# A transformer tower on one core: an earlier query store, a joined first addition, and fillings left out

### What is the reference?

```python
h = concat(token_table[x], cat_table[x])             # (1, 2048, 256)
z = layernorm(h)
q, k, v = z @ Wq, z @ Wk, z @ Wv                     # 16 heads of 64
q, k = rmsnorm(q), rmsnorm(k)
gate = softplus(einsum('bthd,hd->bht', k, u_n) / 8)
bias = where(causal, -dist * omega_eff * gate, -inf)
attn = softmax(einsum('bihd,bjhd->bhij', q, k) / 8 + bias)
h = h + (attn @ v) @ Wproj
h = h + ffn(layernorm(h))
```

### What was edited?

Three things change. The store of the staged queries of two tiles is issued ahead of the store of the value tile, not behind it; that of the keys stays behind. The first addition of each query block, which copied the tile of step 0 into acc by multiplying it with ones, goes; the addition of step 1 reads the ring tiles of steps 0 and 1 and writes their sum. In block 0, where step 1 starts 128 queries later, those 128 columns are still copied. And the tile carry, 32 of whose columns were filled with zeros for each pair and never read, goes.

```diff
-        carry = sb("carry", [P, NMAX], F32, att)
...
+        def adds_at(s_):
+
+            b, j = STEPS[s_]
+            return 0 if j == 0 else 2 if (b, j) == (0, 1) else 1
+
         def added(iv, k, hd):
 
             par, s_ = divmod(k, NSTEP)
-            same = [x for x in range(NSTEP) if on_pool(x, hd) == on_pool(s_, hd)]
+            if STEPS[s_][1] == 0:
+                s_ += 1
+            same = [(x, adds_at(x)) for x in range(NSTEP) if on_pool(x, hd) == on_pool(s_, hd)]
             s = sums[1] if hd == 1 else sums_pool_a if on_pool(s_, hd) else sums[0]
-            return s, iv * (2 * len(same)) + (len(same) * par + same.index(s_) + 1)
+            return s, (2 * iv + par) * sum(n for _, n in same) + sum(n for x, n in same if x <= s_)
 
         def add_up(e, eng, iv, k, hd):
 
             par, s_ = divmod(k, NSTEP)
             b, j = STEPS[s_]
+            if j == 0:
+                return
...
-            if j == 0:
-
+            if j == 1:
+
+                first = PB[:, (2 * k - 2 + hd) % P_RING, :]
+                s = added(iv, k, hd)[0]
                 if not (iv == 0 and par == 0 and b < 2):
                     e.wait_ge(misc_done, sums_done(iv, par, b - 2) if b >= 2 else sums_done(iv, par - 1, b + 2))
-
-                eng.tensor_tensor(dst, src, ones[:, 0:1].broadcast_to([P, BLK]), ALU.mult).then_inc(added(iv, k, hd)[0], 1)
+                if c0:
+                    eng.tensor_tensor(acc[:, b % 2, hd, 0:c0], first[:, 0:c0], ones[:, 0:1].broadcast_to([P, c0]), ALU.mult).then_inc(s, 1)
+                eng.tensor_tensor(dst, first[:, c0:], src, ALU.add).then_inc(s, 1)
             else:
                 e.wait_ge(*added(iv, k - 1, hd))
                 eng.tensor_tensor(dst, dst, src, ALU.add).then_inc(added(iv, k, hd)[0], 1)
...
             def store(t, r, n):
-                at_least(e, v_copied, t + 1)
-                e.dma_start(v_d[bass.ds(t * P, P), :], VS[:, r, :]).then_inc(v_stored[r], 16)
-                if r == 0 and not (t == 0):
-                    stage(n - 1)
-
-            def stage(n):
+                staged = r == 0 and t > 0
+                if staged:
+                    stage_q(n - 1)
+                e.wait_ge(v_copied, t + 1)
+                e.dma_start(v_d[P * t:P * (t + 1), :], VS[:, r, :]).then_inc(v_stored[r], 16)
+                if staged:
+                    stage_k(n - 1)
+
+            def stage_q(n):
                 e.wait_ge(stq_filled, n * 4 + 4)
                 e.dma_start(qT_d[:, :, bass.ds(n * (2 * P), 2 * P)].rearrange("h r t -> r h t"), STQ[:, :, :]).then_inc(q_stored, 16)
+
+            def stage_k(n):
                 e.wait_ge(stk_filled, n * 4 + 4)
                 e.dma_start(kT_d[:, :, bass.ds(n * (2 * P), 2 * P)].rearrange("h r t -> r h t"), STK[:, :, :]).then_inc(k_stored, 16)
 
             tiles(store)
-            stage(NT // 2 - 1)
+            stage_q(NT // 2 - 1)
+            stage_k(NT // 2 - 1)
...
                 if c == b:
-                    v.memset(carry[:, m:m + 1], 0.0)
                 to, src = mxp[:, r, b, 2 * qt + hd, c:c + 1], mx_bank(m)[:, 0:n]
```

More of the change, by code:

```diff
@@ L1402, in max_read @@
                 e.wait_ge(mx_done, count)
-                if c == b:
-                    v.memset(carry[:, m:m + 1], 0.0)
                 to, src = mxp[:, r, b, 2 * qt + hd, c:c + 1], mx_bank(m)[:, 0:n]
```

### Where does the old version spend its time?

One profiled execution on the slowest core, in us unless ns is written; L12 is line 12 of the kernel. 1 busy time (PEld: TensorE's weight loads), 2 busy tenths in 40 slices (PEclk: granted clock), 3 DMA queues, 4 the chain that ended last, 5 costly groups with the idle time before them and its releaser, 6 DMA issues.

```text
span 1077.7 us, 21443 instructions
## 1 busy us (share of the span) xinstructions
PE 977.3 (91%) x7705; PEld 582.3 (54%) x7705; DVE 894.0 (83%) x1992; ACT 669.7 (62%) x1139; POOL 629.8 (58%) x541
## 2 busy tenths in 40 slices
PE   2899999917799999999999999999999999898996
PEld 2677777711354454444444454444444445796664
DVE  6788888858589889889889889989989987586798
ACT  4577766720466666666666566666666667556784
POOL 6778894310575675676675675676576587302343
PEclk9899999955799999999999999999999999899997
DMA  4244454455202402401401401501501200100002
GB/s 160 74 147 128 132 162 150 149 147 140 51 16 60 106 16 60 105 16 59 107 16 52 114 16 46 120 16 41 124 16 40 75 2 2 23 2 1 1 1 78
DMA packets 89553, 74.63 MB, mean 69 GB/s; under 512 B 7218, under 2 KB 84808, under 8 KB 89448
## 3 DMA queue, kind: packets, MB, share of 16 engines
q1 hardware_dynamic: 87336, 69.07, 23.1%
q0 software_dynamic: 1536, 2.11, 0.9%
q10 hardware_dynamic: 576, 2.10, 0.5%
HBM read 46.64 MB, written 27.61 MB: 69 GB/s over the span
## 4 chain that ended last, share of the span: by engine, by line
PE 54%; DVE 17%; issue 13%; POOL 9%; ACT 4%; DMA 2%; SPq 0%; DVEq 0%; POOLq 0%; ACTq 0%
PE PS L1058 17%; PE PS L1040 10%; PE PS L1091 8%; PE PS L1096 8%; PE PS L1141 4%; DVE mxp L1411 4%; DVE acc L423 3%; PE PS L1070 3%; POOL KT L642 2%; POOL E L584 2%; PE PS L1169 2%; POOL KW L637 1%; POOL E L577 1%; DMA qT_d<-STQ 1%; POOL E L578 1%
## 5 line engine op out<-in xcount | busy, mean ns | idle before, releaser
L834 ACT ACTIVATE PB<-PS,bts 128x512 f32<-128x512 f32 (+3 forms) x640 | 382.3, 622 | 179.8 <-PE PS L1096 164.6
L423 POOL TENSOR_TENSOR acc<-acc,PB 128x512 f32<-128x512 f32 (+3 forms) x344 | 389.1, 1143 | 156.6 <-ACT PB L834 149.9
L1411 DVE TENSOR_REDUCE mxp<-PS 128x1 f32<-128x512 f32 x384 | 256.7, 684 | 81.1 <-PE PS L1040 80.5
L1058 PE MATMUL PS<-PB,V 128*64 128x512 f32 (+3 forms) x1280 | 287.6, 528 | 0.0
L1040 PE MATMUL PS<-A,BM 128*64 128x512 f16 (+3 forms) x1280 | 233.2, 364 | 28.5 <-DMA BM<-qT_d 11.1
L1091 PE MATMUL PS<-B,A 128*64 128x512 f16 (+3 forms) x1280 | 228.0, 349 | 4.5 <-DMA B<-mrow 4.1
L1096 PE MATMUL PS<-B,A 128*64 128x512 f16 (+3 forms) x1280 | 227.7, 349 | 0.0
L423 DVE TENSOR_TENSOR acc<-acc,PB 128x512 f32<-128x512 f32 (+3 forms) x232 | 187.0, 806 | 6.1 <-ACT PB L834 5.7
L1408 DVE CUSTOM_DVE_ANT_0 PS<-PS,mask_m 128x128 f32<-128x128 f32 (+3 forms) x256 | 124.3, 494 | 8.1 <-issue 8.1
L1091 PEld LDWEIGHTS PS<-B,A 128*64 128x64 f16 x1280 | 76.2, 110 | 97.2 <-issue 57.8
L1040 PEld LDWEIGHTS PS<-A,BM 128*64 128x64 f16 x1280 | 74.0, 111 | 94.0 <-DVE mxp L1411 28.7
(11 more groups left out here) (204 smaller groups left out, 1409.0 us busy)
## 6 DMA issues: line engine op xcount, KB each, us to landing
v_d<-VS SPq DMA_DIRECT2D x16, 512.0 KB, 2.6
qT_d<-STQ SPq DMA_DIRECT2D x8, 1024.0 KB, 6.2
kT_d<-STK SPq DMA_DIRECT2D x8, 1024.0 KB, 9.5
B<-qT_d SPq DMA_DIRECT2D x32, 256.0 KB, 4.8
A<-kT_d SPq DMA_DIRECT2D x32, 256.0 KB, 2.8
V<-v_d SPq DMA_DIRECT2D x32, 256.0 KB, 3.8
A<-kT_d SPq DMA_DIRECT2D x8, 512.0 KB
BM<-qT_d SPq DMA_DIRECT2D x32, 128.0 KB, 5.3
```

The lines of the kernel that those rows point to most:

```text
L423: eng.tensor_tensor(dst, dst, src, ALU.add).then_inc(added(iv, k, hd)[0], 1)
L834: a.activation(PB[:, unit % P_RING, c0:], s_bank(unit)[:, c0:], ACT.Exp, bias=bts[:, par, hd, s_:s_ + 1], scale=0.125).then_inc(exp_done, 1)
L1058: last = pe.matmul(o_bank(b)[rows, c0:], V[:, j, rows], PB[:, (2 * k + hd) % P_RING, c0:], start=j == 0, stop=j == block_tiles(b) - 1)
L1411: v.tensor_reduce(to, src, AX.X, ALU.max).then_inc(mx_read, 1)
```

### How long did it take before?

| what | value |
|---|---|
| median of 3 runs | 1078.47 us (1078.32 to 1079.31) |
| profiled execution, its own time | 1079.48 us |
| its span in the trace | 1077.7 us |
| busy share of the span: TensorE, VectorE, ScalarE, GpSimd | 91%, 83%, 62%, 58% |
| share of the chain that ended last: TensorE, VectorE, "issue", GpSimd | 54%, 17%, 13%, 9% |
| mean granted TensorE clock | 0.958 |

### Did it help?

Faster: a run takes 1.5% less time than it did.

The changed kernel takes 1062.0 us (1061.6 to 1062.74), the kernel before 1078.89 us in the same comparison: a ratio of 0.9845, interval 0.9833 to 0.9857, or about 17 us less. The forecast was 1066.5 us, with a range of 1060 to 1074.

What follows compares the result with a forecast made beforehand. TensorE was taken as the bound, busy 113.16 of 120 us in projection and 589.78 of 600 in attention, with VectorE its near rival. Gains of 4.5 + 6 + 1.2, about 12 of 1078.5 us, gave 1066.5 us, range 1060 to 1074.

Steps and rivals of the forecast that it cites:

- two larger terms: Projection stage: 4.5 us gained by the earlier query store; attention stage: 6 us gained by work removed from VectorE.
- a third: Maxima ahead of the first pair: 1.2 us gained by dropping about 21 fillings.
- the attention stage gives 6 us, capped at 10.2 us by TensorE's idle time in 600 us: Attention: removed VectorE work counts only where TensorE waits; 6 us gained, at most 10.2 us, TensorE busy 589.78 of 600.
- some 34 us leave VectorE: Attention: VectorE loses 256 fillings, 15 us, and 24 first copies, 21 us, less eight short copies for block 0.
- 1.2 us from 21 fillings ahead of the first pair: The 40 maxima ahead of the first pair: VectorE alone sets the pace, so dropping about 21 fillings gains 1.2 us.
- 4.5 us from the earlier query store: Projection: earlier store removes most of ScalarE's 11.2 us and TensorE's 4.2 us of waits; 4.5 us gained, at most 6.8.
- The way to the other side: Attention: exponentials, then TensorE, wait 0.5 us per block for the held ring tile; 10 us more, 1089 us; slower given 0.05.

### Why the prediction held, and what in it did not

The forecast of 1066.5 us was on the right side and in its range, 4.5 us above the 1062.0 us measured. Its two larger terms named the right stages and were both too small; a third does not exist; and the account of VectorE behind the second was wrong. That the sum came so near is in part luck, as the 6 us for attention was a guess below a cap that does not hold, drawn from a total that did not leave VectorE.

**The main cause: row maxima on VectorE, which TensorE waits for, came late at the start of each head pair, because VectorE operations ahead of them were lengthened by GpSimd operations at the same moment.** Of the 16.7 us that the trace lost, 10.8 us were gained at the starts of pairs, most of them by this; 6.0 us were gained in the projection stage, by the earlier query store. The period of a pair fell from 81.47 to 80.07 us, and all of it between the third output of a pair and three steps into the next. Two operations account for it. The first copy of block 0 took 1.38 us beside a GpSimd addition (686 ns where none ran beside it), ahead of a masked maximum that TensorE waited 0.54 us for. The scaling of eight columns took 0.68 us beside GpSimd's first copies in block 1 (0.17 us where none ran), ahead of a maximum that TensorE waited 0.65 us for (0.40 us after). Joining the additions in block 0 alone gave 0.89 us per pair, joining them in the other blocks alone 0.50 us, together 1.39 of the 1.40 us. Block 1 was not run by itself; that the 0.50 us are the scaling's follows from its fall by 0.51 us, with the intervals of blocks 2 and 3 unchanged.

**That it is the collision and not only VectorE's removed work** was shown by joining block 0's addition on GpSimd alone: VectorE's instructions stayed as they were, its copy fell from 1.38 to 0.78 us, the period by the same 0.60 us, and the kernel took 5.4 us less. So the collision is worth at least 0.60 of block 0's 0.89 us; the other 0.29 us came only where the copy itself no longer stood ahead of the maximum. The Trainium skill says in "SBUF — State Buffer", section "Who interferes with whom", that a VectorE instruction with two SBUF inputs contends with a GpSimd one that reads SBUF, that tensor_scalar can enter modes that contend too, and that whichever comes second waits out the other. By that rule the copy, which multiplies by ones from SBUF, belongs to the kind that contends, and the scaling, a tensor_scalar, can belong to it; the trace agrees, with 1.38 against 0.69 us and 0.68 against 0.17 us, and with GpSimd's 1.45 against 1.00 us where it came second.

**Step "the attention stage gives 6 us, capped at 10.2 us by TensorE's idle time in 600 us": too small, and the cap was none.** The stage gave 10.8 us of 653. TensorE's idle time there fell from 16.9 to 10.1 us (653.20 less 636.30, and 642.40 less 632.34), 6.8 us; the other 4.0 us came out of its busy time, with the same number of matmuls of the same mean duration (383 ns). Their records overlap, and less so where one is held back, so that part of a wait counts as busy: TensorE's busy time was no lower bound for the stage.

**Step "some 34 us leave VectorE": wrong.** Its busy time fell by 7.6 us in all. The 15 us of fillings ran inside the mask operations they stood by: leaving them out alone gave 1078.42 us, a ratio of 0.9997. Of the 21.8 us of copies, 5.3 us were waits for GpSimd (24 copies at the 0.686 us of one alone are 16.5 us), and part of such waiting moved to other operations: in the kernel after the joined additions of 512 columns take 1170 ns on the mean (in block 2 all but one about 1.76 us, beside a GpSimd addition, in block 3 about 0.7 us) and those of 384 columns 1084 ns. By shape, all additions and copies of VectorE together fell only from 208.8 to 204.2 us. The gain did not hang on this total: of VectorE's removed time only that ahead of a maximum that TensorE was about to wait for counted.

**Step "1.2 us from 21 fillings ahead of the first pair": not there.** That stretch took 34.7 us before and 34.6 after, and with the fillings alone left out 34.4. Fillings cost nothing there, and VectorE did not set the pace alone: it waited up to 0.46 us for TensorE ahead of maxima, with the granted clock at 0.50, the 1.2 GHz level, behind a wait of 11.1 us for a query load.

**Step "4.5 us from the earlier query store": the mechanism was right, the size somewhat low.** The projection stage ended 6.0 us earlier in the trace (4 to 6 us, as its end varies between 234.2 and 236.5 us in kernels that leave it alone); the store order alone gave 5.4 us. ScalarE had waited 11.2 us for the store to free its tile, and none of that was left. GpSimd's wait for the normalised keys, the other candidate for the stage's pace, shrank with it from 39.3 to 33.4 us.

**The way to the other side, exponentials that wait once per block for a ring tile held one step longer, did not occur.** After the change the list of waits puts 4.6 us in six places (370 to 930 us) down to the short copy that goes with the joined addition of block 0. These are the pauses of 0.77 us ahead of block 0's last exponentials, and they were there before, put down to TensorE's scores. One of them in the kernel before:

```profile
444.51 0.37 ACT L834 ACTIVATE PB<-PS,bts 128x128 f32<-128x128 f32 x1 [0.77 <-PE PS L1096]
```

and the same in the kernel after, with the next exponentials, those of steps 4 and 5:

```profile
435.96 0.75 ACT L851 ACTIVATE PB<-PS,bts 128x128 f32<-128x128 f32 x2 [0.77 <-DVE acc L430]
...
439.24 2.40 ACT L851 ACTIVATE PB<-PS,bts 128x512 f32<-128x512 f32 x4
```

With ten tiles in the ring and two used per step, the tile of step 0, the one held longer, is written again in step 5, and there ScalarE does not pause. The list shows no other wait of ScalarE for an addition, and no wait of TensorE for exponentials.

### What carries over to other kernels?

An operation on VectorE that takes twice its usual time in one place should be looked at beside GpSimd's line in that stretch: there, moving or shortening the other engine's operation can be worth much of what removing one's own is (here 0.60 against 0.89 us per pair). Before instructions are counted as a gain, see whether their records overlap with their neighbours and whether a consumer waits behind them: here 256 fillings were worth nothing and one copy per pair 0.9 us. A store that frees a tile belongs ahead of one whose wait ends later, where both go through one queue.

### What did the runs show that was not expected?

- A filling of 59 ns that is issued just ahead of a masked maximum on VectorE lies inside the span of that operation in the trace, and leaving it out gave back almost nothing: 894.0 to 892.3 us of busy time for 256 of them, and a ratio of 0.9997.
- A scaling of 8 columns takes as long as four of its kind (0.68 to 0.77 us against 0.17) when GpSimd adds or copies beside it; its small size does not spare it.
- The parts add up: 5.4, 0.4, 6.5 and 4.7 us for the store, the fillings, block 0 and the other blocks are 17.0 us, against 16.9 us of the whole. That they agree to 0.1 us is luck, as the interval of each is 1 us or more to either side.
